# Weights of a late stage issued from another engine's queue, and a ring of four gathered pairs

**Trace summary.** One profiled execution on the slowest core, in us unless ns is written; L12 is line 12 of the kernel. 1 busy time (PEld: TensorE's weight loads), 2 busy tenths in 40 slices (PEclk: granted clock), 3 DMA queues, 4 the chain that ended last, 5 costly groups with the idle time before them and its releaser, 6 DMA issues.

```text
span 1271.7 us, 20252 instructions
## 1 busy us (share of the span) xinstructions
PE 1250.7 (98%) x7006; PEld 1077.2 (85%) x7006; DVE 864.5 (68%) x1414; ACT 489.4 (38%) x821; POOL 291.0 (23%) x395
## 2 busy tenths in 40 slices
PE   7999999999999999999999999999999999999998
PEld 5788888888888989999999999999777887887887
DVE  5544554459654777777777777778667778778675
ACT  4323232221002656656656655555313314214211
POOL 3277873000001122212212221120231030030120
PEclk9999999999999999999999999999998999999999
DMA  8488876202224777677777777685885775875852
GB/s 303 150 284 297 315 281 250 110 11 98 99 72 173 254 247 285 238 254 283 242 251 281 250 258 262 226 291 185 291 289 164 259 246 174 286 257 169 290 167 98
DMA packets 110670, 284.29 MB, mean 224 GB/s; under 512 B 11570, under 2 KB 11698, under 8 KB 104850
## 3 DMA queue, kind: packets, MB, share of 16 engines
q1 hardware_dynamic: 96594, 228.72, 51.1%
q0 software_dynamic: 13872, 54.27, 13.4%
q10 hardware_dynamic: 144, 0.52, 0.1%
HBM read 217.16 MB, written 66.32 MB: 223 GB/s over the span
## 4 chain that ended last, share of the span: by engine, by line
PE 87%; DMA 5%; DVE 4%; issue 2%; ACT 1%; SPq 1%; POOL 0%; DVEq 0%; ACTq 0%
PE bank_h L873 41%; PE bank_o L873 25%; PE bank_h L1135 8%; PE bank_t L1135 6%; PE bank_t L863 2%; PE bank_t L873 2%; DMA rawp<-ewp 2%; DMA rows<-slot_rows,slot_of 2%; PE bank_t L814 1%; DMA w_early<-late_up 1%; DVE rawp L1827 1%; PE bank_o L824 1%; DMA rawp<-swp 1%; DVE w_lo L1730 0%; PE bank_h L806 0%
## 5 line engine op out<-in xcount | busy, mean ns | idle before, releaser
L873 PE MATMUL bank_h<-x_hi,w_hi 128*128 128x256 f32 (+2 forms) x1096 | 348.7, 318 | 0.6 <-DVE x_lo L1620 0.6
L873 PE MATMUL bank_h<-x_hi,w_lo 128*128 128x256 f32 (+2 forms) x1096 | 342.7, 313 | 0.0
L873 PE MATMUL bank_h<-x_lo,w_hi 128*128 128x256 f32 (+2 forms) x1096 | 342.0, 312 | 0.0
L873 PEld LDWEIGHTS bank_h<-x_hi,w_hi 128*128 128x128 f32 (+1 forms) x1096 | 200.3, 183 | 12.5 <-issue 1.1
L873 PEld LDWEIGHTS bank_h<-x_hi,w_lo 128*128 128x128 f32 (+1 forms) x1096 | 200.2, 183 | 12.6
L873 PEld LDWEIGHTS bank_h<-x_lo,w_hi 128*128 128x128 f32 (+1 forms) x1096 | 200.3, 183 | 11.2
L873 PE MATMUL bank_o<-wp_hi,h_hi 128*128 128x512 f32 (+1 forms) x502 | 204.9, 408 | 0.3
L873 PE MATMUL bank_o<-wp_lo,h_hi 128*128 128x512 f32 (+1 forms) x502 | 203.9, 406 | 0.0
L873 PE MATMUL bank_o<-wp_hi,h_lo 128*128 128x512 f32 (+1 forms) x502 | 202.7, 404 | 0.0
L1730 DVE TENSOR_TENSOR w_lo<-raw,w_hi 128x704 fp32r<-128x704 f32 x156 | 132.5, 886 | 56.7 <-ACT w_hi L1197 56.7
L786 POOL DMA_INDIRECT rows<-slot_rows,slot_of x64 | 67.2, 1050 | 302.3 <-DVE res L1827 175.3
(11 more groups left out here) (232 smaller groups left out, 2138.3 us busy)
## 6 DMA issues: line engine op xcount, KB each, us to landing
raw<-ew SPq DMA_DIRECT2D x39, 1408.0 KB, 7.3
rawp<-ewp SPq DMA_DIRECT2D x39, 512.0 KB, 7.8
w_early<-late_up SPq DMA_DIRECT2D x72, 256.0 KB, 3.4
slot_rows<-res SPq DMA_DIRECT2D x32, 512.0 KB, 4.3
x_hi<-late_up SPq DMA_DIRECT2D x48, 256.0 KB, 3.9
x_lo<-late_up SPq DMA_DIRECT2D x48, 256.0 KB, 3.8
xt_in<-xf_transposed SPq DMA_DIRECT2D x11, 1024.0 KB, 8.5
late_up<-raw POOLq DMA_DIRECT2D x6, 1792.0 KB, 8.4
```

The source lines that it names most:

```text
L873: mm = pe.matmul(dst, a, m, start=(first and i == 0), stop=(last and i == 2))
```

**Old kernel.**

- time: 1269.52 us (1268.68 to 1269.83, 3 runs)
- profiled execution: 1273.69 us, span 1271.7 us
- busy in the span: PE, DVE, ACT, POOL: 1250.7, 864.5, 489.4, 291.0 us
- PE on the chain that ended last: 87%
- median from issue to landing, 256 KB weights: `w_early`, `x_hi`, `x_lo` slots: 3.4, 3.9, 3.8 us
- late stage begins: about 895 us
- PE busy from 950 to 1000 us: 45.46 us, mean granted clock 0.93
- PE busy from 1100 to 1150 us: 49.97 us, mean granted clock 1.00

**Computes.**

```python
xf = einsum('bct,bcd->bdt', x, cond_w[subjects]).reshape(-1, 512)
top_p, top_i = top_k(softmax(xf @ gate_w.T), 2)
h = silu(einsum('nc,efc->enf', xf, fc1)) * einsum('nc,efc->enf', xf, fc2)
out_e = einsum('enf,ecf->enc', h, proj)
y = einsum('ne,enc->nc', combine, out_e)          # combine holds top_p at top_i
shared = (silu(xf @ sfc1.T) * (xf @ sfc2.T)) @ sproj.T
out = x + (y + sigmoid(xf @ sgate.T) * shared)
```

**Modification.** The seven loads of each next chunk's weights move from SyncE's program into ScalarE's (`next_weights`), between the operations of `late_chunk`; the loads of the first chunk stay where they were. SyncE waits for whole chunks instead. In the first late block the first result load follows the whole first chunk (before: its second product), the second one the second chunk. The ring of gathered pairs grows from two to four: two in `rows`, one in `g_sb`, one in `h_sb`; GpSimd starts to gather after the first late chunk. In the first block VectorE adds the pairs 0 to 3 in the first eight result rows, 4 to 6 ahead of the chunks of the second team, and 7 in the second result rows; the other blocks keep their order.

```diff
--- before.py
+++ after.py
@@ -199,7 +199,9 @@
         x_t1 = x12
         x_source = {P1: x11, P6: x_t2, P7: x_t3, P5: x_t1, P2: x21, P4: x_t4, P3: x22}
         p1_sb, u2_sb, u3_sb, h1_sb, h2_sb, g1_sb, g2_sb = (raw12[:, q * BN:(q + 1) * BN] for q in range(7))
-        picks = rows_flat.rearrange("p (u k c) -> p u k c", u=2, k=2)
+        picks = [rows_flat[:, u * 2 * C:(u + 1) * 2 * C].rearrange("p (k c) -> p k c", k=2) for u in range(2)] + [
+            a[:, :].rearrange("p (k c) -> p k c", k=2) for a in (g_sb, h_sb)]
+        RING = len(picks)
 
         def late_res(r):
             return res[:, r, :] if r < BT else rawp[:, (r - BT) * C:(r - BT + 1) * C]
@@ -331,7 +333,7 @@
         res_loaded = sem("res_loaded")
         res_stored = sem("res_stored")
         y_stored = [sem("y_stored0"), sem("y_stored1")]
-        picked_in = [sem("picked_in0"), sem("picked_in1")]
+        picked_in = [sem(f"picked_in{u}") for u in range(4)]
         pick_half = sem("pick_half")
         picked_used = sem("picked_used")
 
@@ -609,28 +611,21 @@
                 load_late_w(0, p)
             store_whole(XT - 1, XT - 1 - SINGLE, 0)
 
-            def next_chunk(n, products):
-                for p in products:
-                    sp.wait_ge(late.p_full, PRODUCTS * n + p + 1)
-                    load_late_w((n + 1) % LATE, p)
-
             for b in range(HBLOCKS):
                 for j in range(LATE):
                     n = b * LATE + j
                     if j == 0:
+                        sp.wait_ge(late.p_full, PRODUCTS * (n + 1))
                         if b == 0:
-                            next_chunk(n, (P1, P6))
                             sp.wait_ge(ex.w_lo, PIECES * XT)
                             sp.wait_ge(res_stored, 16 * BLOCKS)
                             all_y_stored(sp)
                             load_late_res(0, 0)
-                            next_chunk(n, range(P7, PRODUCTS))
                         else:
-                            next_chunk(n, range(PRODUCTS))
                             load_late_res(b, 1)
                     elif n + 1 < HBLOCKS * LATE:
-                        next_chunk(n, range(PRODUCTS))
-                    if n == 0:
+                        sp.wait_ge(late.p_full, PRODUCTS * (n + 1))
+                    if n == 1:
                         load_late_res(0, 1)
                     if j == TEAM - 1 and b == 0:
                         load_late_wp(1)
@@ -780,16 +775,18 @@
             gather_rows(XT - 1, 0, 2 * (WHOLE - 1))
 
             def gather_slots(t):
-                u = t % 2
-                at_least(pool, picked_used, t - 1)
+                u = t % RING
+                at_least(pool, picked_used, t - RING + 1)
                 for k in range(2):
-                    pool.indirect_dma_start(picks[:, u, k, :], None, slot_dram,
+                    pool.indirect_dma_start(picks[u][:, k, :], None, slot_dram,
                                             bass.IndirectOffsetOnAxis(slot_of[:, k, t:t + 1].bitcast(U32), 0),
                                             ).then_inc(picked_in[u], 16)
 
             pool.wait_ge(ex.rows_loaded[0], 32 * ((XT + 1) // 2) - 16 * SINGLE)
             pool.wait_ge(ex.t_done, 2 * XT)
+            pool.wait_ge(ex.h_lo, 3 * XT)
             all_y_stored(pool)
+            pool.wait_ge(late.p_full, PRODUCTS)
             for b in range(HBLOCKS):
                 for r in range(HROWS):
                     gather_slots(HROWS * b + r)
@@ -1397,20 +1394,36 @@
                 copy(form(0, p).rearrange("p (k r t) -> p r k t", k=2, r=BT),
                      x_source[p].rearrange("p r (k t) -> p r k t", k=2)).then_inc(late.x_hi, 1)
 
+            def next_weights(n, products):
+
+                if n + 1 < HBLOCKS * LATE:
+                    for p in products:
+                        q = FORM_OF[p]
+                        nc.scalar.dma_start(w_slot[p].bitcast(F32), late_up[(n + 1) % LATE, :, q * SLOT:(q + 1) * SLOT]
+                                            ).then_inc(late.w_in[p], 16)
+
             def late_chunk(n):
 
                 jj = n % TEAM
                 act.wait_ge(late.p_full, PRODUCTS * n + P1 + 1)
                 at_least(act, late.u2, n)
                 copy(p1_sb, bank_t[0][:, :]).then_inc(late.p1_kept, 1)
+                next_weights(n, (P1,))
+                act.wait_ge(late.p_full, PRODUCTS * n + P6 + 1)
+                next_weights(n, (P6,))
+                act.wait_ge(late.p_full, PRODUCTS * n + P7 + 1)
+                next_weights(n, (P7,))
                 act.wait_ge(late.p_full, PRODUCTS * n + P2 + 1)
                 nc.scalar.activation(g1_sb, bank_t[0][:, :], ACT.Silu).then_inc(late.g1, 1)
+                next_weights(n, (P5, P2))
                 act.wait_ge(late.h1, n + 1)
                 copy(late_h[0][:, jj, 0:BN], h1_sb).then_inc(late.h_hi, 1)
                 act.wait_ge(late.c12, n + 1)
                 nc.scalar.activation(g2_sb, g2_sb, ACT.Silu).then_inc(late.g2, 1)
+                next_weights(n, (P4,))
                 act.wait_ge(late.h2, n + 1)
                 copy(late_h[0][:, jj, BN:HB], h2_sb).then_inc(late.h_hi, 1)
+                next_weights(n, (P3,))
 
 
             act.wait_ge(ex.o_full, 2 * (XT - 1))
@@ -1822,9 +1835,9 @@
                 r = t % HROWS
                 if r % BT == 0:
                     dve.wait_ge(late.res_in[r // BT], 16 * (t // HROWS + 1))
-                dve.wait_ge(picked_in[t % 2], 32 * (t // 2 + 1))
+                dve.wait_ge(picked_in[t % RING], 32 * (t // RING + 1))
                 for k, done in enumerate((pick_half, picked_used)):
-                    nc.vector.scalar_tensor_tensor(out=late_res(r), in0=picks[:, t % 2, k, :], scalar=p_top[:, k, t:t + 1],
+                    nc.vector.scalar_tensor_tensor(out=late_res(r), in0=picks[t % RING][:, k, :], scalar=p_top[:, k, t:t + 1],
                                                    in1=late_res(r), op0=ALU.mult, op1=ALU.add).then_inc(done, 1)
                     dve.wait_ge(done, t + 1)
 
@@ -1884,17 +1897,20 @@
             late_x_lo(0, P3)
             for b in range(HBLOCKS):
                 for j in range(TEAM):
-                    if j:
+                    if b and j:
                         late_pick(HROWS * b + j - 1)
                     late_chunk(b * LATE + j)
                 for r in range(HROWS):
                     if r:
                         late_row(b, 0, r)
                     if r % 2 == 0:
-                        at_least(dve, late.o_kept, b * TEAMS * HROWS + min(r, 2 + r // 2) + 1)
-                        late_pick(HROWS * b + 2 + r // 2)
+                        ahead = 2 if b else 0
+                        at_least(dve, late.o_kept, b * TEAMS * HROWS + min(r, ahead + r // 2) + 1)
+                        late_pick(HROWS * b + ahead + r // 2)
                 for j in range(TEAM):
-                    if j != 1:
+                    if b == 0:
+                        late_pick(BT + j)
+                    elif j != 1:
                         late_pick(HROWS * b + 6 + j // 2)
                     if b + 1 < HBLOCKS:
                         for q in ((0,), (1, 2), (3,))[j]:
@@ -1903,6 +1919,8 @@
                 for r in range(HROWS):
                     if r:
                         late_row(b, 1, r)
+                    if b == 0 and r == 2:
+                        late_pick(HROWS - 1)
                     if r < PRODUCTS and b + 1 < HBLOCKS:
                         late_x_lo(b + 1, r)
```

**After the run.** New time over old: 0.9975, so close to no change.

| | before | after |
|---|---|---|
| median time | 1269.60 us (9 runs) | 1266.22 us (9 runs, 1264.58 to 1268.31) |
| ratio, with 95% interval | | 0.9975 (0.9967 to 0.9984) |
| profiled execution, and its span | 1273.69 us, 1271.7 us | 1266.22 us, 1264.2 us |
| mean granted clock in that span | 0.997 | 1.000 |

The kernel is 3.4 us faster. The two profiled executions stand 7.5 us apart, which is the gain that was forecast; but the one of after lies at its kernel's median, and the one of before 4.1 us above its own. That distance is as large as the missing gain.

A forecast was written before the change was run, and what follows sets the result against it. TensorE was taken to bound the late stage, so only its gaps could be won: 8.8 + 1.3 - 2 = 8.1 us, discounted to 7.5 us, giving 1262 us, range 1258 to 1269.

The forecast's parts named there:

- What was at stake: First of the four late blocks: TensorE's gaps and lost clock, 2.8 + 5.4 + 3.4 = about 11.6 us.
- The clock's price: After the 4.2 us gap in the first late block: granted clock 0.51 then 0.81, lost shares 2.4 and 1.0 us.
- The wait for VectorE: First late block: TensorE's 5.4 us behind late gathered pairs; with the clock loss, 8.8 us expected to go nearly whole.
- The weights: First late block: 2.8 us of waits for the third chunk's weights, no longer queued behind result loads; 1.5 us left.
- The later requests: Last two products' weights requested later, each with 5.2 us against medians of 3.4 to 3.9; charged 2 us over three blocks.
- 16 waits of 1 us: Strongest way to slower: short weight margins fail at every pair of neighbouring chunks, about 1277 us; slower by over 0.2%: 0.11.
- 1.3 - 2: Weights' terms in the sum: 1.3 us won in the first late block, 2 us charged for later requests over three blocks.

**Why the prediction fell short.**

The direction was right and the size was not: 7.5 us were forecast, 3.4 us (ratio 0.9975, 0.9967 to 0.9984) were measured. The main cause of the measured gain is the ring of four pairs together with the later first result loads. With these two parts alone, the weights left on SyncE's queue, the kernel took 1267.33 us, ratio 0.9981 (0.9967 to 0.9995); the whole change took 1266.03 us in its second run (0.9978), which cannot be told from it. Without the later result loads there was no gain: 1268.31 us and 1.0001 with the ring and the queue, 1269.31 us and 0.9998 with the ring alone. The queue's move alone gave 1270.10 us and 1.0010. In its profile the kernel after leaves TensorE 3.5 us of waits in the late stage, where the two profiles of the kernel before have 8.2 and 4.8 us (a second profile of the kernel after, of a longer execution, has 4.5), and its mean granted clock is 1.000 in all 21 executions. Not separated are the ring's own parts (four pairs, the later start of the gathers, the new order of the additions), and the later result loads were not run without the ring.

**What was at stake was read from an execution that was not an ordinary one.** This step failed, and with 4.1 us it is as large as the error. The prediction counted 11.6 us: 2.8 of waits for weights, 5.4 of waits for VectorE, 3.4 of clock lost after one gap of 4.2 us (at the fourth chunk's seventh product, not its fourth). All three were in the profile, whose execution took 1273.69 us where the median was 1269.5; the two numbers stood beside each other, 4 us apart, and the sum was taken from the forecast median all the same. Run again, the kernel before showed its profile at 1267.56 us, 1.7 us below the median: 1.1 us of waits for weights, 3.7 us for VectorE (2.8 at the longest), no fall of the clock. Over 38 executions of it the mean granted clock was 0.996 to 0.998 in 12 (median span 1268.6 us), 0.999 in 22 (1266.9 us) and 1.000 in 4 (1265.4 us); the median span fell by 2.9 us, from 1267.1 to 1264.2. How much of that is idle time and how much clock is not settled. By these medians it would be 1.2 and 1.7 us, an estimate; but of 29 more executions on a second chip the five at 1.000 have a median span of 1263.5 us, no longer than the 1264.1 us of the kernel after there, which would leave all of it to the clock. No trace of an execution at 0.999, the most frequent kind, was taken, so where its clock falls stays open.

**The clock's price was counted too high.** The 3.4 us were the lost shares of two whole stretches of 5 us, 955 to 965 us, and 0.95 us of the first was part of the wait already counted. In work the fall cost 2.9 us: the four products behind the gap, from 955.95 to 964.29 us, took 8.34 us, where four at full clock take 5.44 (1.36 each). In the rows of that profile the one at 964.29 us begins the fifth product:

```profile
955.95 0.79 PE L1135 MATMUL bank_h<-w_hi,x_lo 128*128 128x512 f32 x1 [4.18 <-DVE raw L1846]
958.67 0.63 PE L1135 MATMUL bank_t<-x_hi,w_early 128*128 128x512 f32 x1
959.10 0.63 PE L1135 MATMUL bank_t<-x_lo,w_early 128*128 128x512 f32 x1
964.29 0.39 PE L1135 MATMUL bank_h<-w_hi,x_hi 128*128 128x512 f32 x1
```

**The wait for VectorE did not go "nearly whole".** The mechanism was right: gathers ahead of need, and no more additions held up by pairs on the way. But the additions that moved ahead of the second team's chunks now meet other work there. Ahead of its part of the fifth chunk VectorE does one pair (1.53 us), which it did not do there before, and two of the sums that prepare the next block's inputs (1.22 and 1.23 us); TensorE then waits 1.6 us for it at that chunk's seventh product. In the second and third block, where VectorE does the two sums there but no pair, TensorE does not wait at that point. VectorE's timeline of the kernel after:

```profile
954.40 1.53 DVE L1840 SCALAR_TENSOR_TENSOR rawp<-rows,p_top,rawp 128x512 f32<-128x512 f32 x2
955.96 1.22 DVE L1820 TENSOR_TENSOR picked<-picked,xt_in 128x1024 f32<-128x1024 f32 x1
957.22 1.23 DVE L1820 TENSOR_TENSOR raw<-picked 128x1024 f32<-128x1024 f32 x1
```

This wait of 1.6 us is in the profile of each kernel that has the ring. Of the 5.4 us, 2.4 stayed. No run took the pair away from this point again.

**The weights.** The prediction said that they no longer queue behind the two 1 MB result loads, which are issued later, without telling which of the two counts, and placed all 2.8 us of waits in the third chunk (1.2 of it was at the second chunk's fifth product). The runs put it down to what is in flight beside them: with a queue of their own but early result loads TensorE still waited 2.8 us for weights in the first block, with the later loads 0.5 and 0.6 us in the two profiles of the kernel after; on the shared queue with later result loads it did not wait for weights in that block at all. The Trainium skill says as much in "DMA: Bandwidth & Descriptors", section "Issuing engines are not separate DMA queues": transfers issued from several engines run on the same 16 DMA engines and interleave. The runs here agree, 0.9981 without the queue's move and 0.9978 with it.

**The later requests** for the last products' weights, charged at 2 us over three blocks and feared at 16 waits of 1 us, cost less: all waits for weights after the first block come to 0.6 us in the first profile of the kernel after and to 0.7 + 0.7 us in the second. The loads were issued at the start of ScalarE's operations, 0.7 us sooner than counted.

**Luck.** Between the two profiled executions, 7.5 us apart, the forecast looks right. Its terms were not: VectorE's wait gave 3.0 us of 5.4, the clock 2.9 of 3.4, and the weights, later requests included, gave 1.7 us where the sum had 1.3 - 2. That 7.6 us came out where 8.1 were added up is errors that cancel.

**What to carry to other kernels.**

Before a gap in a profile is priced, compare the profiled execution's own time with the median: here it stood 4 us above, and a second profile of the same kernel, of a shorter execution, had 3.4 us less of waits and no fall of the clock. The same holds for the profile of an experiment. Deeper prefetch puts its transfers somewhere; move the large transfers that nobody needs yet out of that stretch in the same change, or the wait changes its name. When work that waits for data is moved, count what the engine already does at the new place.

**What the runs showed of the hardware.**

The clock's fall is not a fixed price of a gap. In the kernel before it fell after a wait of 4.2 us in one execution and not after one of 2.8 us in another; with the ring alone after 3.9 us; with the queue alone after waits of 0.7 and 2.1 us with 1.6 us of work between them, and in the same execution not after a single wait of 3.1 us. With the ring, the queue and early result loads it did not fall after waits of 1.1 and 1.4 us, again with 1.6 us of work between them. Two stretches of the execution with the queue alone, the first behind the pair of waits, the second around the single one:

```profile
915.00:920.00 5.00, 5.00 (x20) 4.05 (x19) 2.52 (x4) 1.80 (x3) 0.00 (x0) 0.83 0.51 186
945.00:965.00 20.00, 16.87 (x75) 13.66 (x74) 15.33 (x21) 4.18 (x7) 6.46 (x6) 1.00 0.67 211
```

Where it falls, the matmuls that follow run at the lower of the two levels, 1.2 instead of 2.4 GHz, until it rises again: in the profile of the kernel before they start 0.43 us apart (958.67 and 959.10 us) instead of 0.23. The Trainium skill's "TensorE: Matmul & The Clock Gate", section "Part 1: The HAM clock gate (the "warmup" mystery)", names these two levels, and the trace agrees. What a fall cost in work was 2.9 us there (four products in 8.34 us instead of 5.44), 2.5 us with the ring alone (two products, from 919.69 to 924.90 us, in 5.21 instead of 2.72) and 1.7 us with the queue alone (three, from 912.66 to 918.45 us, in 5.79 instead of 4.08). The lost share of a stretch is more than that, 0.17 of 20 us or 3.4 us in the first two, because it counts the part of the fall that lies in the wait itself.
